# Last head group of a fused attention and feed-forward kernel: weight split, scale means and ternary steps placed elsewhere

### What does this kernel compute?

```python
x = x + fp8_cross_and_self_attention(ln(x), ctx)      # 8 groups of 2 heads, D = 128
x = x + einsum("btd,rde->bte", ln(x), factors) / sqrt(8) + bias
x = x + linear_attention(ln(x), ctx, mask)            # 16 heads of 16
x = x + L1_ffn(ln(x))

# inside the attention: the output is projected from a rounded copy
catq = fp8(bf16(clip(cat / smooth, -448, 448)))
out  = catq @ wproj.T * scale

# inside L1_ffn: both weight matrices (1024 x 256) are made ternary first
scale = mean(abs(W))
q     = clip(round(W / (scale + 1e-8)), -1, 1) * scale
Wt    = W + (q - W)
z     = x @ Wt_syn.T + b_syn
hidden = where(z >= top_102nd(z), relu(z), 0)
y     = layernorm(x + hidden @ Wt_out.T + b_out)
```

### What does the change do?

The split of the last projection's weights on VectorE moves from step 35 to step 37, behind that step's maximum. In step 35 VectorE only multiplies and frees the output bank (the new `spread_output`), and the clipping and rounding preparation follows behind the maximum of step 36. The factor sum's first part moves from step 37 to step 38, and its last part is cut in two around a tile's preparation. On ScalarE the two sums of magnitudes are taken in steps 35 and 36 instead of both in step 35, and the four ternary steps of the first matrix move from steps 36, 37 and the stretch behind step 38 to places behind step 38 and among the copies of transposed probabilities. The small product of the magnitudes on TensorE and its scaling on VectorE move from step 36 to step 37. The two halves of the straight-through addition on VectorE each move one place later.

```diff
@@ -816,27 +816,24 @@
                     item(n, g, 3)
                 if r in (1, 2) and G + 3 < PACKAGES:
                     weight_squares(G + 3, [[0], [1, 2]][r - 1])
-                if U == STEPS - 4:
+                if U == STEPS - 2:
                     act.wait_ge(abs_scaled, 1)
                     ternary(flat(syn_sb), 0, [0])
-                if U == STEPS - 3:
-                    ternary(flat(syn_sb), 0, [1])
-                if G == LAST and r == 0:
+                if G == LAST and r in (0, 1):
 
                     act.wait_ge(syn_in, 16 * 2)
-                    for n, w in enumerate((syn_sb, wout_sb)):
-                        act.activation(magnitudes, flat(w), ACT.Abs, accum_out=absum[:, 4 + n:5 + n])
-                        act.drain()
-                    act.sem_inc(abs_ready, 1)
-
-            ternary(flat(syn_sb), 0, [2])
+                    act.activation(magnitudes, flat((syn_sb, wout_sb)[r]), ACT.Abs, accum_out=absum[:, 4 + r:5 + r])
+                    act.drain().then_inc(abs_ready, 1)
+
             output_tile(3, 0)
-            ternary(flat(syn_sb), 0, [3])
+            ternary(flat(syn_sb), 0, [1])
             exps(STEPS - 1)
             take_turned(STEPS - 2, 0)
             x_transposed()
             take_turned(STEPS - 2, 1)
+            ternary(flat(syn_sb), 0, [2])
             take_turned(STEPS - 1, 0)
+            ternary(flat(syn_sb), 0, [3])
             take_turned(STEPS - 1, 1)
             x_transposed()
             act.wait_ge(q_full[0], 1)
@@ -1252,8 +1249,8 @@
                 if U == 0:
                     stay_busy(2, pT[1][:], t_free[1])
                     turn_key_values()
-                if G == LAST and r == 1:
-                    pe.wait_ge(abs_ready, 1)
+                if G == LAST and r == 2:
+                    pe.wait_ge(abs_ready, 2)
                     reuse(m_free)
                     pe.matmul(pM[:, 0:2], ones[:], absum[:, 4:6], start=True, stop=True).then_inc(p_full, 1)
             output_tile(3, 0)
@@ -1487,14 +1484,19 @@
                 dve.drain()
                 return ts(dst, dst, 2.0 ** -6, ALU.max, 1.5 * 2.0 ** 20, ALU.mult)
 
-            def quantise(U, late):
+            def spread_output(k):
+
+                dve.wait_ge(fq_in, k + 1)
+                dve.tensor_tensor(fq[:, k % 2, :], pO[:, S:2 * S], fraw[:, k % 2, :], ALU.mult).then_inc(o_free, 1)
+                dve.drain()
+
+            def quantise(U, late, spread=False):
 
                 for g, h in finished_at(U, late):
                     k = seen.next(fq_in) - 1
+                    if h >= 2 and not spread:
+                        spread_output(k)
                     dve.wait_ge(fq_in, k + 1)
-                    if h >= 2:
-                        dve.tensor_tensor(fq[:, k % 2, :], pO[:, S:2 * S], fraw[:, k % 2, :], ALU.mult).then_inc(o_free, 1)
-                        dve.drain()
                     if k >= 2:
                         dve.wait_ge(cat_ready, k - 1)
                     ts(fbf[:, k % 2, :], fq[:, k % 2, :], FP8_MAX, ALU.min, -FP8_MAX, ALU.max)
@@ -1685,11 +1687,15 @@
                     take_turned(U - 1, 0)
                 if r == 4:
                     quantise(U - 1, 1)
+                if U == LAST * UNITS + 1:
+                    quantise(U - 1, 1, spread=True)
                 if U < STEPS - 2:
                     quantise(U, 0)
                 if r == 0:
                     package_scales(G + 2)
                 if U == STEPS - 3:
+                    split_weights(G + 2)
+                if U == STEPS - 2:
                     sum_factors(0, 4)
                 if U == 2:
 
@@ -1702,18 +1708,18 @@
                         split_weights(G + 2, piece)
                 if 1 <= r <= 3 and more and U != 1:
                     statistics(r - 1)
-                if r != 3:
+                if U == LAST * UNITS:
+                    spread_output(seen.n[id(fq_in)])
+                elif r != 3:
                     quantise(U, 1)
                 if U == 0:
                     take_key_values()
                     ts(ident_top, ident[:], RECIP_TOP, ALU.mult)
                     dve.memset(ones16, 1.0)
                     dve.drain()
-                if r == 0 and G == LAST:
-                    split_weights(G + 2)
                 if r == 4 and 1 <= G < NG - 1:
                     accumulate(G - 1)
-                if G == LAST and r == 1:
+                if G == LAST and r == 2:
                     dve.wait_ge(p_full, seen.next(p_full))
                     ts(absum[:, 0:2], pM[:, 0:2], 1.0 / (N * H), ALU.mult).then_inc(m_free, 1)
                     dve.drain()
@@ -1819,8 +1825,9 @@
                 dve.drain().then_inc(done, 1)
                 yield
 
-            sum_factors(4, 8)
+            sum_factors(4, 6)
             quantise_tile(2, 0)
+            sum_factors(6, 8)
             quantise_tile(3, 0)
             maxima(STEPS - 1)
             add_projections(0)
@@ -1829,7 +1836,6 @@
             apply_norm(0, 0)
             probabilities(STEPS - 1)
             ternary_steps = straight_through(flat(syn_sb), syn_ready)
-            next(ternary_steps)
             dve.wait_ge(late_in, 16 * NLATE)
             add_rows(xres[:, 0], xres[:, 0], ffn_bias_rows, 0)
             residual(1, 0, 0)
@@ -1839,6 +1845,7 @@
             add_rows(xres[:, 1], xres[:, 1], bo_rows, 0)
             next(ternary_steps)
             quantise_tile(2, 1)
+            next(ternary_steps)
             quotients(0)
             quantise_tile(3, 1)
             residual(2, 1, 0)
```

### What does the profiler show before the change?

The page is one execution under the profiler, slowest core; times in us unless marked ns, Lnnn a source line. Parts: engine busy times, 40 slices in busy tenths (PEclk is TensorE's granted clock), DMA queues, the critical chain, the costliest instruction groups (busy, mean ns, idle before and its releaser), DMA issues.

```text
span 570.3 us, 11518 instructions; the slowest of 8 cores (564.6 to 570.3 us)
## 1 busy us (share of the span) xinstructions
PE 502.8 (88%) x3788; PEld 372.8 (65%) x3788; DVE 428.5 (75%) x1251; ACT 400.3 (70%) x793; POOL 274.5 (48%) x466
## 2 busy tenths in 40 slices
PE   1989969898999999999999999999997979667775
PEld 0467645677878787887887877778775858343233
DVE  4878864888798788788888878866856874747984
ACT  1776755688678668868866865875786745688873
POOL 2100672297388278557738837864681210217011
PEclk9999977999999999999999999999997979998999
DMA  6403030003002000300300100010353000000000
GB/s 190 149 3 113 3 111 2 1 1 112 1 1 80 33 2 1 113 2 1 113 1 1 39 0 2 2 39 2 104 204 109 0 1 1 1 1 0 1 1 18
DMA packets 5755, 22.20 MB, mean 39 GB/s; under 512 B 1216, under 2 KB 2368, under 8 KB 4288
## 3 DMA queue, kind: packets, MB, share of 16 engines
q1 hardware_dynamic: 4992, 20.59, 10.8%
q10 hardware_dynamic: 704, 0.89, 0.6%
HBM read 21.21 MB, written 0.26 MB: 38 GB/s over the span
## 4 chain that ended last, share of the span: by engine, by line
PE 29%; issue 26%; ACT 19%; POOL 9%; DVE 6%; POOLq 4%; ACTq 4%; DVEq 3%
PE pS L893 9%; PE pM L893 8%; PE pO L893 7%; ACT pT_cross L717 5%; POOL nat L471 4%; ACT stage L623 3%; ACT xp L657 3%; PE pT L999 3%; ACTq L660 2%; POOL qk L481 2%; ACT nat L595 2%; POOL rstd_n L467 2%; DVEq L1448 2%; ACT qk L595 1%; DVE bnst_k L1434 1%
## 5 line engine op out<-in xcount | busy, mean ns | idle before, releaser
L471 POOL TENSOR_SCALAR nat<-nat,minus_n,rstd_n 128x128 f32<-128x128 f32 x184 | 96.8, 542 | 4.4 <-issue 4.4
L893 PE MATMUL pO<-pT_cross,v 128*128 128x256 f32 (+3 forms) x442 | 94.0, 363 | 0.0
L893 PEld LDWEIGHTS pO<-pT_cross,v 128*128 128x128 f32 (+1 forms) x442 | 76.9, 193 | 8.0
L893 PE MATMUL pS<-kx,qk 128*128 128x512 f16 (+1 forms) x384 | 72.3, 339 | 4.3 <-ACT xp L657 3.6
L595 ACT ACTIVATE nat<-pM,gsp 128x256 f32<-128x256 f32 x82 | 36.2, 462 | 49.7 <-PE pM L893 47.7
L999 PE MATMUL pT<-ident,xp 128*128 128x128 f32 (+1 forms) x480 | 66.8, 280 | 0.5 <-ACT xT_space L595 0.5
L1447 DVE TENSOR_REDUCE mx<-pS 128x1 f32<-128x1601 f32 x32 | 58.1, 1816 | 7.7 <-PE pS L893 7.5
L893 PEld LDWEIGHTS pS<-kx,qk 128*128 128x128 f16 x384 | 35.0, 99 | 41.8 <-issue 4.6
L657 ACT ACTIVATE xp<-pS,nmx,expscale 128x1601 f32<-128x1601 f32 x32 | 54.0, 1688 | 9.2 <-DVE nmx L1338 9.0
L999 PEld LDWEIGHTS pT<-ident,xp 128*128 128x128 f32 (+1 forms) x480 | 56.3, 144 | 3.6 <-ACT xT_space L595 0.9
L893 PE MATMUL pM<-w16m,ctx_space 128*128 128x256 f16 (+1 forms) x456 | 56.8, 273 | 0.8
(11 more groups left out here) (306 smaller groups left out, 1125.4 us busy)
## 6 DMA issues: line engine op xcount, KB each, us to landing
wraw<-wg SPq DMA_DIRECT2D x8, 1024.0 KB, 6.1
wraw<-wp SPq DMA_DIRECT2D x8, 512.0 KB, 8.0
nat<-factors SPq DMA_DIRECT2D x1, 2048.0 KB, 10.3
nat<-ctx_t SPq DMA_DIRECT2D x2, 800.5 KB, 7.7
w16m<-wsyn SPq DMA_DIRECT2D x1, 1024.0 KB, 6.9
w16m<-wout SPq DMA_DIRECT2D x1, 1024.0 KB, 9.9
stage<-w_small ACTq DMA_DIRECT2D x1, 512.0 KB, 10.4
wraw<-w_small SPq DMA_DIRECT2D x2, 256.0 KB, 10.2
```

Source lines behind the costliest of these rows:

```text
L471: i = pool.tensor_scalar(rows_[:, r, :], rows_[:, r, :], minus_n[:, r:r + 1], rstd_n[:, r:r + 1], ALU.add, ALU.mult)
L893: i = pe.matmul(o, a, b, start=first and n == 0, stop=last and n == len(pairs) - 1, skip_group_check=lax)
```

### How fast was the old version?

| what | value |
|---|---|
| median of 2 runs | 598.61 us (572.42 and 624.81) |
| profiled execution, its own time | 572.1 us |
| profiled execution, span of its slowest core | 570.3 us (cores: 564.6 to 570.3) |
| granted TensorE clock, mean of a core | 0.971 to 0.985 of full speed |
| busy share: TensorE, VectorE, ScalarE, GpSimd | 88%, 75%, 70%, 48% |

### What happened to the run time?

Run time stayed within half a per cent, up by 0.35%.

Over 22 runs the changed kernel has a median of 574.73 us, the kernel before 573.22 us over 21 runs. The ratio is 1.0035, with a 95% interval of 1.0023 to 1.0047: the change made the kernel slower by 0.35%, 2.0 us. The medians are over all executions, while the ratios use only the comparable ones, in which no group of cores ran long at a visibly lower granted clock, so 2.0 us is more than the difference of the medians, and the 598.61 us that stand ahead of the prediction are the middle of one comparable time, 572.42 us, and one other. The profiled execution took 574.36 us.

The account below looks back on a forecast made before the run. The prediction took the loop of scores, maximum and exponential as the bound: 3.3 us plus 2.0 us gained, 2.0 us given back, so 572.1 less 3.3 is 568.8 us, between 564.5 and 573.5 us.

Parts of the forecast that it names:

- The split ahead of the maximum of step 36 costs 3.3 us there: VectorE, step 36: with the split gone from step 35, the maximum was to start about 3.3 us earlier.
- TensorE's clock gives another 2.0 us in step 37, 5.3 us in all: TensorE, scores of step 37: if its clock stays up, another 2.0 us gained, 5.3 us by step 37.
- The split fits into step 37 in place of the factor sum; the maximum of step 39 starts 1.7 us late, 2.0 us are given back and 3.3 us are left: VectorE, steps 37 to 39: split replaces factor sum; step 39's maximum about 1.7 us late; 5.3 less 2.0 leaves 3.3 us.
- The two ternary steps fit ScalarE's gaps, with perhaps 0.2 us lost: ScalarE's copies: two ternary steps of some 2.1 us each fit gaps such as the 2.02 us one, perhaps 0.2 us lost.
- What is left of the shift arrives at the end: From the first tile's rows through the bisection to the end: the remaining shift carries through, 572.1 less 3.3 us.
- The slower way that was named: VectorE's step 38 backlog idles TensorE before the last projection; clock halves, products take twice as long; about 575 us.

### Why was the prediction wrong?

The prediction was 568.8 us, between 564.5 and 573.5 us, 3.3 us faster. The kernel became 0.35% slower (ratio 1.0035, 1.0023 to 1.0047), 2.0 us, with a median of 574.73 us.

**The main cause of the slowdown** is the place of the last two ternary steps of the first feed-forward matrix on ScalarE. The change put them between its copies of the last steps' transposed probabilities, and TensorE waits for the last of those copies. With these two steps alone put ahead of the last exponential, the kernel took 571.38 us, a ratio of 0.9974 (0.9951 to 0.9997) to the kernel before: the change's loss turns into a small gain. Of the 5.3 us between forecast and measurement some 3.5 us go with these two steps. The other 1.8 us are a gain of 3.3 us that was forecast and came to 1.5 us; the traces put them down to VectorE, which gave back more of its lead than the prediction had.

**Step by step.**

- *The split ahead of the maximum of step 36 costs 3.3 us there.* Right. In the changed kernel that maximum starts 3.16 us earlier, in the mean of the cores as on the slowest.
- *TensorE's clock gives another 2.0 us in step 37, 5.3 us in all.* Right for the one core that was read, where the lead came to 5.13 us; too large for the others. In the profile before, the maximum of step 37 started 19.90 us behind that of step 35 on the slowest core and 17.93 us on four of the others, which had not lost their clock. The mean lead at step 37 was 3.72 us.
- *The split fits into step 37 in place of the factor sum; the maximum of step 39 starts 1.7 us late, 2.0 us are given back and 3.3 us are left.* This step failed. From the maximum of step 37 to that of step 39 the lead fell by 2.85 us on the slowest core (5.13 to 2.28 us) and by 3.17 us in the mean (3.72 to 0.55 us). VectorE had no room in steps 37 and 38 on the cores with a full clock. The 2.36 us for which it had waited ahead of step 37's maximum on the slowest core were made by that core's slow clock; core 0 had 0.37 us. On core 0 the stretch from the maximum of step 37 to that of step 39 was as follows, first before, then after (length, then busy time of TensorE, its weight loads, VectorE, ScalarE and GpSimd, then the granted clock, the DMA share and GB/s):

```profile
435.48:454.57 19.09, 18.28 (x134) 15.18 (x133) 16.92 (x39) 15.90 (x23) 4.91 (x8) 1.00 0.00 1
```

```profile
431.64:454.30 22.66, 19.23 (x140) 15.83 (x139) 19.97 (x44) 12.75 (x19) 5.78 (x8) 1.00 0.00 1
```

  VectorE's busy time grew by 3.05 us and the stretch by 3.57 us, more than the 3.16 us won ahead of it. What came in were the split, 2.0 us, and the scaling of the magnitudes' means, 1.2 us from its start to the next maximum, which the prediction did not count at all; it had stood in step 36, where VectorE still waited for the scores behind it. On this core the projection starts at the same point as before (36.83 against 36.82 us behind the maximum of step 35), now behind 2.26 us of waiting for VectorE. With three of the factor sum's seven additions left out of the changed kernel, that wait was zero, the maximum of step 39 came 2.47 us earlier, and the kernel, which then does less work, took 570.47 us, a ratio of 0.9961 (0.9948 to 0.9974). With VectorE's part of the change alone (split, clipping and factor sum) it took 571.74 us (0.9983, 0.9970 to 0.9997), 1.0 us faster where 3.3 us had been forecast.
- *The two ternary steps fit ScalarE's gaps, with perhaps 0.2 us lost.* This step failed too, and it turned the sign. The gaps had their length from a TensorE at half clock: before the change, the turn of probabilities ahead of the copy took about 1.9 us on six of eight cores, and the two gaps were 2.02 and 2.31 us on the slowest. On the two cores where the turn took 1.04 us they were together 2.8 us, and the two steps need 4.2 us. After the change the turn was down to 1.04 to 1.36 us on six cores, the copy was due earlier, and the steps stood in the way: TensorE's wait for the copy, 0.67 us on every core before, was 1.54 to 1.93 us on these six. On the two cores whose turn still took 1.91 us the steps did fit, and the wait stayed at 0.67 us. With the rest of the change alone (ScalarE's steps and magnitude sums, the means and the straight-through additions) the kernel took 575.12 us (1.0052, 1.0033 to 1.0070). The Trainium skill says on the page "PSUM — Partial Sum Buffer", in "Engine vs sequencer instructions", that the queues of ScalarE, VectorE and GpSimd are strictly first in, first out. The trace agrees: on the slowest core the copy waited on ScalarE for about 1.0 us with its input ready, until the ternary step ahead of it was done.
- *What is left of the shift arrives at the end.* Right from the last layer on: from the end of the first tile's scores of the last layer to the end of the kernel it was 77.1 to 78.3 us on every core of all eight kernels profiled. Ahead of that a cost was missing, which the prediction put at nothing. These scores took 3.67 us at full clock and about 5.3 us on four of eight cores after the change, on one of eight before (6.42 us there). With the two ternary steps earlier it was none of eight. In the eight profiles together the longer form shows on 20 of 32 cores of the kernels with these steps among the copies, and on 1 of 32 of the others.
- *The slower way that was named* was that VectorE's backlog leaves TensorE idle ahead of the projection and its clock falls there. The idle time came (2.26 us), and on five of the eight cores the second half of the projection took 1.89 instead of 1.05 us, and on one more both halves together took 3.70 us. It was a part of the loss: the mean lead of 0.95 us at the projection's start had become a loss of 0.26 us at the first tile's first transposition behind it. Of these 1.2 us, 0.5 us are not due to the clock: core 0, whose projection kept full clock, lost them too.

**What stays open.** Why the clock falls in the last scores is not settled. Filling ScalarE's wait with products of no use closed the wait and left the last scores at 5.37 us on six of eight cores, so TensorE's idling in that wait is not the reason. The ratio of that kernel (0.9983, 0.9948 to 1.0017) is nevertheless below the change's, some 1.5 us by the medians, which its profile does not explain. With the two ternary steps earlier and the three additions left out together only two comparable times were had (569.86 and 569.99 us). Which share of the 3.0 us that the rest of the change costs alone belongs to the moved means and which to the ternary steps was not separated by a run; in the trace the stretch from the maximum of step 37 to that of step 38 was 1.24 us longer in it.

### What carries over to other kernels?

Work taken off an engine ahead of one wait only helps if the engine has idle time between there and the next point where another engine waits for it; add up its busy time over the whole stretch, on a core that keeps its clock, and count everything that moves with it, however small. Idle gaps can be made by a slow clock on another engine and close as soon as that clock is back, as here the gaps ahead of the copies, 4.33 us on the slowest core and 2.8 us on two others. Fill work among copies that feed TensorE should be shorter than the shortest gap over all cores; the same steps cost nothing that showed in front of an exponential that waited for VectorE in any case.

### What was not expected of the hardware?

In one program with the same data flow on eight cores, the granted clock split the cores: in the kernel before, the scores of step 37 took 2.2 us at full clock on some and 4.18 us on the slowest. In the changed kernel with ScalarE's wait filled, the granted clock of the last scores fell to 0.69 on core 0 although it had been 1.00 in the 17.9 us ahead of them, in which TensorE was never idle for as long as 1 us at a time. A group of products that took 3.67 us at the upper of the two levels, 2.4 and 1.2 GHz, then took 5.37 us, so that it ran at the lower one for a part of its time. The Trainium skill states on the page "TensorE: Matmul & The Clock Gate", in "What's actually happening", that only the half and the full rate occur. Lengths of 1.03 and 1.89 us for the two halves of one projection, not quite one to two, are near to that but do not prove it.
